# Conv pre-activation layer on eight cores: partition maximum by TensorE, raw odd columns, warm-up matmuls, last stores on two queues

## The chip, the cores and the metric

The kernel runs on all 8 cores of one Trainium2 chip. Each core takes two of the 16 images and works alone; weights are the same for all. The metric is device time in microseconds of the slowest core. The median of three runs before the change is 345.12 us (344.56 to 345.38).

## What is computed

The input `x` is (16, 64, 192, 192) in fp32. It is normalised by groups of two channels. The first 16 channels ("att") go through a 13x13 convolution with fixed weights plus a 3x3 depthwise convolution whose kernel depends on the image; the other 48 ("idt") pass through. A 64x64 mix of channels, a bias and the input itself are added.

```python
z = _gn(x)                                   # groups of two channels
F_att, F_idt = z[:, :16], z[:, 16:]
pooled = F_att.mean(axis=(2, 3))
h1 = gelu(pooled @ w1.T + b1)
k = (h1 @ w2.T + b2).reshape(B, 16, 3, 3)    # one 3x3 kernel per image and channel
out = concat([conv13x13(F_att, lk_filter) + depthwise3x3(F_att, k), F_idt], axis=1)
return x + einsum('bchw,oc->bohw', out, fusion_w) + fusion_b
```

## The kernel before

**Tiling.** An image is cut into 6 stages of 32 rows, so a core has stages 0 to 11 (`S = 12`, `T = 6`). The 3x3 kernel is added into the middle blocks of the 13x13 weights, so the convolution is one set of matmuls. Each fp32 operand is split into a high and a low fp16 part (`w_hi`, `w_lo`, `z_hi`, `z_lo`) and three products are summed. The convolution along columns is done from three column sets: `XE` and `XO`, in which the odd columns are subtracted, and `XS`, the odd columns themselves. Stages 0 and 1 are multiplied directly (`multiply_direct`, L1145: 16 weight blocks x three column sets x three products = 144 matmuls each); stages 2 to 11 use nine smaller products `k` = 0 to 8 (`PRODUCTS`, L82).

**Before the first matmul.** SP loads the first image's att channels in six chunks (L425) and the raw rows of stage 0 (`load_raw`, L343), then the weights: `wf` (L429), whose landing `mid_loaded` counts, `ef` (`edge_loaded`, L432) and `m_base`. ScalarE's queue loads constants, the filter for its maximum, the other half of the raw rows, `taps` and the second part of the constants (L573 to L577). VectorE takes statistics of each chunk (`chunk_statistics`, L758). A scale for the weights comes from two maxima over all partitions: VectorE reduces along the free axis into `mags` (L959), GpSimd reduces over partitions (`partition_all_reduce`, L556), and VectorE makes `wscale` of it (L965 to L970, `scale_ready`). Group sums over partitions are small matmuls (L1086, L1091). `att_scales_of` (L792) gives the scale and shift of the normalisation and `pw1`, the input of the small network.

**Order written out by hand.** Each engine runs the list of its block from top to bottom. For stage 0, ScalarE normalises the right copy of the columns (`normalise`, L583), copies the odd columns into `zx` (`odd_columns`, L597), takes the high parts (`direct_high`, L609) and scales the weights (`scaled`, L579). VectorE normalises the other copy (`normalise_rest`, L860), subtracts (`direct_columns`, L869) and makes low parts (`direct_low` for z, L874; `low_of` for weights, L819). GpSimd adds the two column parities of the weights into the `XS` set (L558, L560) and adds row pairs into `eab` and `wab` (L563, L564); from stage 2 on it does `differences` (L491) and `split_low` (L522). PE starts on `z_ready` 1 and `static_low` 2 (L1208), and its blocks for `XE` and `XO` wait for `z_rest` (L1214).

**The image's other channels.** VectorE takes statistics of twelve x tiles (`tile_statistics`, L764) between other work; `BEFORE` (L152) says ahead of which tile it joins the results of stages 0 and 1 (`join_direct`, L878). `x_mean_of` ends them. In stage 2 PE, VectorE and ScalarE pass the group sums on in turn (`x_group_of` after product 1, `x_all_of` after 2, `x_bias_of` after 5; `x_root_of`, L664; `x_mix_of`, L846, writes the mixing weights `wx`). Then the outputs of earlier stages can be mixed: `fusions` (L114) lays eight units of `fuse` (L1180) behind products 5 to 8 of stage 2, and VectorE evacuates each (`evacuate`, L922). In the same stage VectorE takes the six chunks of the next image (`A_CHUNKS`, L153), and PE needs their mean (`att_mean`) in stage 3.

**SP's queue.** It holds all loads and stores in one order. `load_raw` of stage 1 waits for both normalisations of stage 0 (L347), later ones for `z_cols`. The x tiles of slots 4 to 6 wait for the first image's chunk statistics, those from slot 7 on for the fifth low weight (L446), since their slots hold the chunks and `ef` until then. Behind the last `fuse` SP stores the last two tiles, four DMAs each (L473 to L477).

## Time and profile before

| | before |
|---|---|
| median of 3 runs | 345.12 us |
| profiled execution | 346.21 us |
| its span, slowest core (core 6) | 344.4 us |
| spans of the other cores | 341.6 to 343.2 us |
| PE busy | 300.0 us (87%) |
| VectorE, ScalarE, GpSimd busy | 60%, 48%, 40% |
| HBM read and written | 36.26 and 18.87 MB |

The span is the time from the first to the last instruction of a core; some 1.8 us of the execution lie outside it. Rows of a timeline give start and duration in microseconds; several like instructions in a row are merged ("x2"), and the duration then is that of all. PE is TensorE's matmul, PEld its weight load, DVE VectorE, ACT ScalarE, POOL GpSimd, SPq and ACTq the queues that issue DMAs. The bracket gives the engine's idle time before an instruction and what released it; "issue" is a wait for nothing that the profile shows. Some buffers share memory with the x tiles, so `ef`, `eab` and the first image's chunks appear as `xr`.

### The profile page before, as it was taken

How to read it: one execution, taken by the hardware profiler on the slowest of the kernel's cores; microseconds unless marked ns; L12 is line 12 of the kernel's file. 1: busy time of each engine (PE TensorE's matmuls, PEld its weight loads, DVE VectorE, ACT ScalarE, POOL GpSimd, SP SyncE). 2: the span in 40 equal slices, each digit the busy share in tenths (PEclk: the TensorE clock that was granted, in tenths of full speed). 3: DMA queues.
4: the chain of work that ended last, by engine and by line, in shares of the span. 5: the costliest groups of instructions: out<-in, count | busy, mean ns of one | idle time of the engine just before them, and what ended most of it. 6: DMA issues, size and time to landing. Idle time of an engine off the chain costs nothing.

```text
span 344.4 us, 6758 instructions; the slowest of 8 cores (341.6 to 344.4 us)
## 1 busy us (share of the span) xinstructions
PE 300.0 (87%) x2670; PEld 246.9 (72%) x2670; DVE 208.4 (60%) x406; ACT 165.5 (48%) x194; POOL 138.4 (40%) x85
## 2 busy tenths in 40 slices
PE   0020799999999889999999999999999999999990
PEld 0020355555988768878988888999888888888870
DVE  2657989999578365475468788423543543443371
ACT  1017975393876451850862945749376061050020
POOL 3005052638735433597435661575533714000000
PEclk9999999999999999999999999999999999999998
DMA  7997994899527785599699999594058553443446
GB/s 165 260 288 129 205 193 81 149 220 225 72 58 198 187 160 146 151 205 226 185 203 182 263 199 239 146 181 61 2 138 208 138 135 96 116 129 103 116 114 183
DMA packets 42271, 55.58 MB, mean 161 GB/s; under 512 B 4352, under 2 KB 40192, under 8 KB 42240
## 3 DMA queue, kind: packets, MB, share of 16 engines
q1 hardware_dynamic: 41344, 54.09, 70.8%
q10 hardware_dynamic: 896, 1.06, 1.2%
q8 instruction: 21, 0.34, 0.5%
q14 instruction: 10, 0.08, 0.1%
HBM read 36.26 MB, written 18.87 MB: 160 GB/s over the span
## 4 chain that ended last, share of the span: by engine, by line
PE 84%; DMA 4%; DVE 4%; issue 3%; SPq 2%; POOL 1%; ACT 0%; DVEq 0%; ACTq 0%
PE conv L1127 51%; PE fus L1199 18%; PE conv L1153 12%; DMA wf<-in_wbase 4%; PE fus L1153 2%; DVE w_lo L820 1%; SPq L334 1%; DVE xr L932 1%; DVE a_stats L761 1%; POOL wf L558 1%; SPq L356 0%; PE conv L1199 0%; DVE y L910 0%; ACT w_hi L581 0%; SPq L430 0%
## 5 line engine op out<-in xcount | busy, mean ns | idle before, releaser
L1127 PE MATMUL conv<-z_hi,w_lo 128*128 128x192 f16 (+1 forms) x720 | 177.9, 247 | 0.0
L1127 PE MATMUL conv<-z_lo,w_hi 128*128 128x192 f16 (+1 forms) x720 | 177.9, 247 | 0.0
L1127 PE MATMUL conv<-z_hi,w_hi 128*128 128x192 f16 (+1 forms) x720 | 177.8, 247 | 0.0
L645 ACT ACTIVATE xr<-y 32x384 f32<-32x384 f32 x92 | 50.6, 549 | 111.5 <-DVE y L910 101.0
L1127 PEld LDWEIGHTS conv<-z_lo,w_hi 128*128 128x128 f16 x720 | 70.3, 98 | 12.4 <-issue 12.4
L1127 PEld LDWEIGHTS conv<-z_hi,w_hi 128*128 128x128 f16 x720 | 70.5, 98 | 7.4
L932 DVE SCALAR_TENSOR_TENSOR xr<-fus,bias,rest 128x384 f32<-128x384 f32 x94 | 56.7, 613 | 30.2 <-PE fus L1199 29.5
L1199 PE MATMUL fus<-xr,wx 128*128 128x384 f32 x188 | 72.1, 496 | 1.8 <-DVE xr L932 1.8
L1127 PEld LDWEIGHTS conv<-z_hi,w_lo 128*128 128x128 f16 x720 | 70.3, 98 | 0.0
L594 ACT ACTIVATE z_f<-z_f,shf,scl 64x2112 f32<-64x2112 f32 (+2 forms) x30 | 50.7, 1704 | 2.1 <-DVE shf L796 1.5
L768 DVE BATCH_NORM_STATS2 x_stats<-xr 96x6 f32<-96x512 f32 x72 | 43.6, 673 | 0.0
L1199 PEld LDWEIGHTS fus<-xr,wx 128*128 128x128 f32 x188 | 31.2, 190 | 12.6 <-issue 2.9
L526 POOL TENSOR_TENSOR z_lo<-zx,z_hi 128x735 f16<-128x735 f32 x10 | 16.6, 1657 | 57.4 <-ACT z_hi L627 57.4
L494 POOL TENSOR_TENSOR zx<-z_f,zx 128x539 f32<-128x539 f32 x10 | 16.0, 1600 | 52.3 <-ACT zx L607 52.2
L1153 PE MATMUL conv<-z_hi,w_hi 128*128 128x384 f16 (+1 forms) x80 | 27.3, 341 | 10.4 <-DVE w_lo L820 10.4
L499 POOL TENSOR_TENSOR zd<-zx 128x735 f32<-128x735 f32 x20 | 33.4, 1692 | 0.8
L910 DVE SCALAR_TENSOR_TENSOR ab<-conv,cscale,s 128x192 f32<-128x192 f32 x20 | 8.3, 417 | 40.8 <-ACT s L636 28.1
L526 POOL TENSOR_TENSOR z_lo<-zd,z_hi 128x735 f16<-128x735 f32 x20 | 32.5, 1647 | 0.0
L910 DVE SCALAR_TENSOR_TENSOR y<-conv,cscale,y 128x192 f32<-128x192 f32 x40 | 15.8, 412 | 20.6 <-PE conv L1127 20.5
L1153 PE MATMUL conv<-z_lo,w_hi 128*128 128x384 f16 (+1 forms) x80 | 27.2, 340 | 0.0
L1153 PE MATMUL conv<-z_hi,w_lo 128*128 128x384 f16 (+1 forms) x80 | 27.2, 340 | 0.0
L1153 PEld LDWEIGHTS conv<-z_hi,w_hi 128*128 128x128 f16 x80 | 8.1, 101 | 16.3 <-issue 11.4
(119 smaller groups left out, 248.5 us busy)
## 6 DMA issues: line engine op xcount, KB each, us to landing
xr<-in_x SPq DMA_DIRECT2D x60, 288.0 KB, 7.7
out<-xr SPq DMA_DIRECT2D x48, 288.0 KB, 3.6
rest<-in_x SPq DMA_DIRECT2D x48, 96.0 KB, 2.8
out<-xr SPq DMA_DIRECT2D x48, 96.0 KB, 3.6
z_f<-in_x SPq DMA_DIRECT2D x32, 132.0 KB, 7.5
xr<-in_x SPq DMA_DIRECT2D x6, 384.0 KB, 11.1
att_in<-in_x SPq DMA_DIRECT2D x6, 384.0 KB, 9.2
xr<-in_wbase SPq DMA_DIRECT2D x1, 1024.0 KB, 16.7
```

What stands on the lines that cost most here:

```text
L334: eng.dma_start(chunk(image, k), att_v[image, k, 0:ATT].rearrange("c g n -> (c g) n")).then_inc(att_loaded[k], 16)
L494: engine.tensor_tensor(zx[:, XE, :, :], z_f[:, s % 2, :, 0:ZC:4], odd, ALU.subtract)
L499: last = engine.tensor_tensor(zd[:, j, :, :, :], zx[:, :, 2 * j:2 * j + 2 * ZR - 1:2, :], zx[:, :, 1:ZI:2, :], ALU.subtract)
L526: last = engine.tensor_tensor(z_lo[:, s % 2, j, :, :, :], at, z_hi[:, s % 2, j, :, :, :], ALU.subtract)
L594: last = nc.scalar.activation(dst, src, ACT.Identity, bias=shift, scale=scale)
L645: last = nc.scalar.activation(dst, src, ACT.Copy)
L768: last = nc.vector.bn_stats(x_stats[0:XIDT, 3 * (index % TILES) + h, :], xr[0:XIDT, n % R, 512 * h:512 * h + 512])
L910: nc.vector.scalar_tensor_tensor(out=dst, in0=in0, scalar=cscale[:, 0:1], in1=src, op0=ALU.mult, op1=ALU.add).then_inc(post, 1)
L932: nc.vector.scalar_tensor_tensor(out=xr[:, load_of(i) % R, cols], in0=fused(g), scalar=bias[:, image:image + 1], in1=rest[:, i % 2, cols], ...
L1127: ins = nc.tensor.matmul(dst[:, :, n0:n1], w, z[:, par, j, e, p:p + NR, n0 + m:n1 + m], start=(first and i == 0 and n == 0), stop=(last an ...
L1153: ins = nc.tensor.matmul(dst[:, :, n0:n1], w, z[:, e, by:by + NQ, n0 + m:n1 + m], start=(first and i == 0 and n == 0), stop=(last and i == ...
L1199: nc.tensor.matmul(fused(g), wx[:, image, :], xr[:, n % R, HALF * (u % TA):HALF * (u % TA) + HALF], start=True, stop=True).then_inc(fuse_d ...
```

## The change

- **Partition maximum.** GpSimd's all-reduce goes. PE turns `mags` (128x2) into two rows with a unit matrix, VectorE takes the maximum of each row and puts the two on a diagonal, PE spreads them over the partitions with the ones matrix, and VectorE copies them out. VectorE does this between chunks 4 and 5.
- **Loads.** `wf` is loaded ahead of SP's half of the raw rows. `taps` and the second constants move from ScalarE's queue to SP's, behind the weights. `load_raw(4)` moves ahead of the next image's chunks.
- **Stage 0.** VectorE makes the odd columns itself from raw rows (`normalise_odd`) into a `zx` that GpSimd has cleared. Weight scalings and their low parts come ahead of the normalised rest, and the `XE` and `XO` columns after `z_ready`.
- **GpSimd** waits for the last low part of stage 1 (`z_rest` 4) before `eab` and `wab`. The low part of `eab` moves behind the third x tile.
- **Warm-up.** After `hidden_of(0)` PE multiplies 11 fp32 matrices of 128x128 whose result nobody reads.
- **Stages 1 and 2.** `join_direct(0)` comes one tile earlier, `join_direct(1)` is split in two; in stage 2 the steps of the x statistics move to products 3, 4 and 6, the root to product 4, and the first fusion to product 6.
- **Last stores.** SP and ScalarE's queue take half of them each.

```diff
--- before.py
+++ after.py
@@ -90,7 +90,7 @@
...
-CONST = (("ag", 128), ("az", 128), ("ac", 128), ("ones", 128), ("w1", HID), ("b1", HID), ("w2", NT * HID), ("b2", NT), ("delta", ATT),
+CONST = (("ag", 128), ("az", 128), ("ac", 128), ("ones", 128), ("w1", HID), ("b1", HID), ("w2", NT * HID), ("b2", NT), ("delta", ATT), ("unit", 128),
@@ -116,7 +116,7 @@
...
     n = FUSE_STEP[s % T] if s else 0
-    k0 = FUSE_FIRST if s % T == 2 else FUSE_LATER
+    k0 = 6 if s == 2 else FUSE_FIRST if s == T + 2 else FUSE_LATER
@@ -149,7 +149,9 @@
...
 EDGES = [s for s in range(S) if s % T in (0, T - 1)]
-BEFORE = 3, 7, 11
+BEFORE = 2, 7, 10, 11
+WARM = 11
+X_SLOTS = {2: (3, 4, 6), T + 2: (1, 2, 5)}
@@ -224,6 +226,7 @@
...
         magmax = sb("magmax", [128, 2])
+        magdiag = sb("magdiag", [128, 2])
@@ -249,6 +252,8 @@
...
         mags_ready = sem("mags_ready")
+        mags_turned = sem("mags_turned")
+        mags_top = sem("mags_top")
@@ -287,6 +292,7 @@
...
         z_top = sem("z_top")
+        z_cleared = sem("z_cleared")
@@ -424,15 +430,17 @@
...
                 load_chunk(sp, 0, k)
-            load_raw(sp, 0, (1,))
...
                              .rearrange("p (b n) -> p b n", b=2)).then_inc(mid_loaded, 16)
+            load_raw(sp, 0, (1,))
...
                          wbase[:, 0:n_edge].rearrange("p (e n) -> p e n", e=2)).then_inc(edge_loaded, 16)
+            sp.dma_start(taps[:, :, :], tap.rearrange("p (n t) -> p n t", t=NT)).then_inc(taps_loaded, 16)
...
                          wbase[:, n_edge + n_base:n_edge + 2 * n_base]).then_inc(base_loaded, 16)
+            sp.dma_start(cst[:, MIX:NCONST], consts[:, MIX:NCONST]).then_inc(mix_loaded, 16)
@@ -445,12 +453,13 @@
...
                 load_x(n)
+            load_raw(sp, 4)
...
             for s in range(S):
-                if 0 < s < S - 3:
+                if 1 < s < S - 3:
@@ -470,10 +479,9 @@
...
-            last_tiles = range(TPS * (S - 1), TPS * S)
-            for i in last_tiles:
+            for i in range(TPS * (S - 1), TPS * S):
                 sp.wait_ge(out_ready, units_until(i))
-                for part, k, ch in idt_parts + att_parts:
+                for part, k, ch in (idt_parts[0], att_parts[0]):
@@ -552,14 +560,14 @@
...
             nc.gpsimd.memset(rest[0:XIDT, :, :], 0.0).then_inc(rest_cleared, 1)
-            pool.wait_ge(mags_ready, 1)
-            nc.gpsimd.partition_all_reduce(magmax[:, :], mags[:, :], 128, MAX).then_inc(mags_max, 1)
+            nc.gpsimd.memset(zx[:, XS, :, :], 0.0).then_inc(z_cleared, 1)
...
             pool.wait_ge(mids_ready, 1)
+            pool.wait_ge(z_rest, 4)
@@ -573,8 +581,6 @@
...
             load_raw(act, 0, (0,))
-            act.dma_start(taps[:, :, :], tap.rearrange("p (n t) -> p n t", t=NT)).then_inc(taps_loaded, 16)
-            act.dma_start(cst[:, MIX:NCONST], consts[:, MIX:NCONST]).then_inc(mix_loaded, 16)
@@ -670,21 +676,21 @@
...
             att_root_of(0)
-            normalise(0, 0)
-            odd_columns(0)
-            act.wait_ge(z_mid, 1)
-            direct_high(0, XS)
...
             scaled(w_hi[:, JB, :, 0, 1, :], wf[:, :, 3, :], static_high)
-            act.wait_ge(z_cols, 1)
-            direct_high(0, XE)
-            direct_high(0, XO)
+            normalise(0, 0)
+            act.wait_ge(z_mid, 1)
+            direct_high(0, XS)
...
             scaled(w_hi[:, JA, :, 1, :, :], ef[:, :, 0:4:2, :], static_high)
+            act.wait_ge(z_left, 1)
+            direct_high(0, XE)
+            act.wait_ge(z_cols, 1)
+            direct_high(0, XO)
@@ -693,14 +699,15 @@
...
             direct_high(1, XS)
-            for ix in (1, 0):
-                normalise(2, ix)
+            normalise(2, 1)
+            act.wait_ge(z_left, 2)
+            direct_high(1, XE)
             act.wait_ge(z_cols, 2)
-            direct_high(1, XE)
             direct_high(1, XO)
+            normalise(2, 0)
+            share_direct(0)
...
             scaled(w_hi[:, JAB, :, 1, :, :], eab, static_high)
-            share_direct(0)
@@ -722,10 +729,12 @@
...
                         share(s)
-                    if k == 2 and t == 2:
-                        x_root_of(image)
+                    if s == T + 2 and k == 2:
+                        x_root_of(1)
...
                         att_root_of(1)
+                    if s == 2 and k == 4:
+                        x_root_of(0)
@@ -740,6 +749,10 @@
...
             place(S - 1, 1)
+            for i in range(TPS * (S - 1), TPS * S):
+                act.wait_ge(out_ready, units_until(i))
+                for part, k, ch in (idt_parts[1], att_parts[1]):
+                    store_part(act, i, part, k, ch)
@@ -857,9 +870,17 @@
...
+            def normalise_odd():
...
+                dve.wait_ge(raw_loaded[0], 64)
+                dve.wait_ge(z_cleared, 1)
+                for ix, a, b, r0, r1 in normalise_jobs(0):
+                    last = nc.vector.tensor_scalar(zx[a:b, XS, r0:r1, 1 - ix:MW - ix], z_f[a - 64 * ix:b - 64 * ix, 1, r0:r1, 5 - 2 * ix:5 - 2 * ix + 4 * NW - 3:4],
+                                                   scl[a - 64 * ix:b - 64 * ix, 0:1], shf[a - 64 * ix:b - 64 * ix, 0:1], ALU.mult, ALU.add)
+                last.then_inc(z_mid, 1)
...
-                dve.wait_ge(raw_loaded[0], 64)
@@ -875,10 +896,10 @@
...
-            def join_direct(s):
+            def join_direct(s, columns=range(2)):
...
                 dve.wait_ge(shared_out, s + 1)
-                for e in range(2):
+                for e in columns:
@@ -957,33 +978,38 @@
...
             link(nc.vector.tensor_reduce(mags[:, 0:1], lk_all[:, :], AX.X, ALU.max, apply_absolute_value=True), mags_ready)
-            for k in range(4, CHUNKS):
-                chunk_statistics(0, k)
-            att_mean_of(0)
...
+            chunk_statistics(0, 4)
+            dve.wait_ge(mags_turned, 1)
+            link(nc.vector.tensor_reduce(magmax[0:2, 0:1], fus[0:2, 0, 0:128], AX.X, ALU.max))
+            link(nc.vector.tensor_scalar(magdiag[0:2, :], c("unit")[0:2, 0:2], magmax[0:2, 0:1], float(NPOS), ALU.mult, ALU.mult), mags_top)
             dve.wait_ge(mags_max, 1)
+            link(nc.vector.tensor_copy(magmax[:, :], fus[:, 1, 0:2]))
...
             link(nc.vector.tensor_scalar(wcap[:, :], wcap[:, :], TINY, None, ALU.max))
+            chunk_statistics(0, 5)
+            att_mean_of(0)
...
             att_scales_of(0)
-            normalise_rest()
-            direct_columns(0, XE)
-            direct_low(0, XS, z_ready)
-            kernel_pre(0)
-            direct_columns(0, XO)
+            normalise_odd()
...
             low_of(w_lo[:, JB, :, 0, 1, :], w_hi[:, JB, :, 0, 1, :], wf[:, :, 3, :], static_low)
+            kernel_pre(0)
+            direct_low(0, XS, z_ready)
+            normalise_rest()
+            dve.wait_ge(z_norm, 2)
+            direct_columns(0, XE)
+            direct_columns(0, XO)
...
             direct_low(0, XO, z_rest)
-            kernel_of(0)
...
             low_of(w_lo[:, JA, :, 1, :, :], w_hi[:, JA, :, 1, :, :], ef[:, :, 0:4:2, :], static_low)
+            kernel_of(0)
@@ -1000,16 +1026,17 @@
...
             direct_low(1, XO, z_rest)
-            dve.wait_ge(static_high, 5)
-            low_of(w_lo[:, JAB, :, 1, :, :], w_hi[:, JAB, :, 1, :, :], eab, static_low)
...
                     join_direct(0)
+                if n == BEFORE[0] + 1:
+                    dve.wait_ge(static_high, 5)
+                    low_of(w_lo[:, JAB, :, 1, :, :], w_hi[:, JAB, :, 1, :, :], eab, static_low)
...
                     mids_low_of(0, JAB)
-                if n == BEFORE[2]:
-                    join_direct(1)
+                if n in BEFORE[2:]:
+                    join_direct(1, (n - BEFORE[2],))
@@ -1044,8 +1071,8 @@
...
                         add_product(s, 4)
-                        if t == 2:
-                            x_bias_of(image)
+                        if s == T + 2:
+                            x_bias_of(1)
@@ -1062,6 +1089,8 @@
...
                             place_rest(1)
+                    if s == 2 and k == 6:
+                        x_bias_of(0)
@@ -1201,9 +1230,16 @@
...
             nc.tensor.matmul(small[:, 16:16 + HID], c("ones"), abs1[:, :], start=True, stop=True).then_inc(bound_sum, 1)
+            pe.wait_ge(mags_ready, 1)
+            nc.tensor.matmul(fus[0:2, 0, 0:128], mags[:, :], c("unit"), start=True, stop=True).then_inc(mags_turned, 1)
+            pe.wait_ge(mags_top, 1)
+            nc.tensor.matmul(fus[:, 1, 0:2], c("ones")[0:2, :], magdiag[0:2, :], start=True, stop=True).then_inc(mags_max, 1)
...
             hidden_of(0)
+            pe.wait_ge(scale_ready, 1)
+            for n in range(WARM):
+                nc.tensor.matmul(fus[:, 1, 0:128], c("ag"), c("ones"), start=True, stop=True)
@@ -1230,8 +1266,8 @@
...
                     whole(s, k)
-                    if t == 2 and k in (1, 2, 5):
-                        {1: x_group_of, 2: x_all_of, 5: x_bias_of}[k](image)
+                    if t == 2 and k in X_SLOTS[s]:
+                        (x_group_of, x_all_of, x_bias_of)[X_SLOTS[s].index(k)](image)
@@ -1291,6 +1327,7 @@
...
         "fb": fb[cc][:, None],
+        "unit": np.eye(128, dtype=np.float32),
```

## Rows read from the trace of the kernel before

**Rows 1.** The page: busy time of the engines over the span, and TensorE's granted clock in 40 slices

```profile
PE 300.0 (87%) x2670; PEld 246.9 (72%) x2670; DVE 208.4 (60%) x406; ACT 165.5 (48%) x194; POOL 138.4 (40%) x85
...
PEclk9999999999999999999999999999999999999998
```

**Rows 2.** The cores: span and mean granted clock

```profile
core 0: 343.2 us, clock 0.995
...
core 6: 344.4 us, clock 0.996
```

**Rows 3.** The chain of work that ended last, core 6: start, us, what

```profile
7.17 14.60 DMA wf<-in_wbase
21.77 7.84 issue
```

**Rows 4.** Timeline of core 6: start, us, engine, line, op, out<-in, [idle before <-releaser]

```profile
15.92 0.38 POOL L556 PARTITION_ALL_REDUCE magmax<-mags  x1 [12.54 <-DVE mags L959]
...
21.84 1.02 PE L1091 MATMUL small<-a_st,cst 128*128 128x4 f32 x4 [0.63 <-DVE a_st L786]
...
24.60 0.16 DVE L796 SCALAR_TENSOR_TENSOR shf<-small,scl 128x1 f32<-128x1 f32 x1
...
24.86 2.40 ACT L594 ACTIVATE z_f<-z_f,shf,scl 64x1728 f32<-64x1728 f32 x2 [1.49 <-DVE shf L796]
...
25.25 1.66 DVE L865 TENSOR_SCALAR z_f<-z_f,scl,shf 64x1728 f32<-64x1728 f32 x2
...
27.28 1.75 SPq L356 DMA_DIRECT2D z_f<-in_x  x4
...
28.47 1.13 DVE L871 TENSOR_TENSOR zx<-z_f,zx 128x539 f32<-128x539 f32 x1 [1.56 <-ACT zx L607]
...
29.51 0.71 DVE L876 TENSOR_TENSOR z_lo<-zx,z_hi 128x539 f16<-128x539 f32 x1
...
31.32 3.10 POOL L560 TENSOR_TENSOR xr<-xr 128x1024 f32<-128x1024 f32 x1
...
32.41 3.75 DVE L820 SCALAR_TENSOR_TENSOR w_lo<-wf,wscale,w_hi 128x768 f16<-128x768 f32 x2 [0.15 <-ACT w_hi L581]
...
36.31 0.48 PE L1153 MATMUL conv<-z_hi,w_hi 128*128 128x384 f16 x1 [10.44 <-DVE w_lo L820]
```

**Rows 5.** Timeline of core 0, same columns

```profile
23.55 0.16 DVE L796 SCALAR_TENSOR_TENSOR shf<-small,scl 128x1 f32<-128x1 f32 x1
...
25.48 1.25 POOL L558 TENSOR_TENSOR wf<-wf 128x512 f32<-128x512 f32 x1 [9.30 <-issue]
...
31.75 1.94 DVE L820 SCALAR_TENSOR_TENSOR w_lo<-wf,wscale,w_hi 128x768 f16<-128x768 f32 x2
...
33.83 0.48 PE L1153 MATMUL conv<-z_hi,w_hi 128*128 128x384 f16 x1 [9.02 <-DVE w_lo L820]
```

**Rows 6.** Timeline of core 6, PE alone, where its pace changes

```profile
41.36 0.33 PE L1153 MATMUL conv<-z_lo,w_hi 128*128 128x384 f16 x1
41.52 0.33 PE L1153 MATMUL conv<-z_hi,w_lo 128*128 128x384 f16 x1
```

**Rows 7.** Core 6, around stage 2: GpSimd, chain, ScalarE, VectorE, PE's waits

```profile
76.63 4.64 POOL L526 TENSOR_TENSOR z_lo<-zd,z_hi 128x735 f16<-128x735 f32 x2
...
86.29 4.03 PE conv L1127 x48
...
93.99 1.28 ACT L666 ACT_TABLE_LOAD   x1
...
96.88 0.35 DVE L852 SCALAR_TENSOR_TENSOR wx<-cst,x_rstd 128x128 f32<-128x128 f32 x1
...
PE small L1086 <- DVE a_st L781: 1.1, 1, 1.1
```

**Rows 8.** Core 6, the end: chain and timeline

```profile
335.83 5.84 SPq L327 DMA_DIRECT2D out<-xr  x8
...
336.48 0.62 DVE xr L932
```


## The prediction

> **What bounds the kernel now.** I read the page first, then the cores, then the chain of waits, and only then the timelines. The page gives PE 87% of the span and no other engine over 60% [rows 1]. So a gain must come from the stretches in which PE has nothing to do. The chain has three of them. From 0 to 36.31 us PE waits for its first weights; from 36.31 to 336.48 us it works almost without a break; after the last evacuation (337.10 us) 7.3 us of stores are left [rows 3, 4, 8]. In the first stretch the chain names a DMA into `wf` that lands at 21.77 us and then 7.84 us of "issue" before GpSimd adds the two halves of `wf` [rows 3]. GpSimd's instruction before that is the all-reduce at 15.92 us [rows 4]. So the reader is to see that neither data nor VectorE holds it: something after the all-reduce does. On core 0 the same sum begins at 25.48 us and PE at 33.83 us, so the length of this gap varies from core to core [rows 5].
>
> **The start.** Removed: the all-reduce and what follows it. Then GpSimd's sum waits for its data alone. It landed at 21.77 us; two raw loads now come behind it and two more loads leave the other queue, so I take 20 us. The sum ends by 21.8 us, long before anyone wants it. Added: two fp32 TensorE products, a reduction, a scaling and a copy on VectorE. A product pair costs 0.5 to 0.6 us (four instructions took 1.02 us [rows 4]). This round of about 2 us stands between chunks 4 and 5, where VectorE mostly waits for the chunk's data; less is loaded ahead of that chunk, so I take the statistics' chain 0.9 us earlier, with bounds 0 and 1.5. `att_scales` then comes at 23.9 us in place of 24.76 [rows 4].
>
> From there the path is VectorE's. Pooled values 0.45 us. The odd columns from raw rows: four instructions, two of 432 elements and two of 48, source stride four. At the rate of the strided subtraction (539 elements in 1.13 us [rows 4]) the large ones cost 0.9 us and all four 2.1 us; were they as fast as contiguous ones, 1.0 us. I take 2.1, since that row has the same stride. Two `low_of` take 1.94 us on core 0 [rows 5], but 3.75 us on core 6, where GpSimd's `ef` sum of 3.10 us ran beside them [rows 4]. The `ef` sum now falls into just this stretch, as its weights land later than `wf`; I charge one such block, 1.8 us, bounds 0 and 2.4. Then `kernel_pre` 0.2, the low half of the odd columns 0.71 [rows 4] and 0.15 to PE. Sum: 23.9 + 0.45 + 2.1 + 1.94 + 1.8 + 0.2 + 0.71 + 0.15 = 31.2 us for PE's start, bounds 29 and 32. ScalarE is not late: its two scalings (about 1.8 us) and `normalise` (2.40 us [rows 4]) end near 28. Core 6 gains 5.1 us. Core 0 has its scales 1.05 us earlier (23.55 against 24.60 [rows 4, 5]), so it starts at 30.1 and gains 3.7.
>
> **Warm-up and the next block.** In the profile 16 starts from 36.31 to 41.36 us are 0.316 us apart, and after that 0.16 [rows 4, 6]: the 1.2 GHz level, then the 2.4 GHz level, though the row of granted clock shows full speed [rows 1]. That costs 16 x 0.15 = 2.4 us. The eleven fp32 products (22 instructions at some 0.21 us apart, from four in 1.02 us less the tail of the last) take 4.7 us, from about 25 to 29.7, and end before PE is wanted; were they 0.33 each, they would hold PE until 32.2. So the first block of 12 matmuls can run in 2.0 us. But the even columns are now made only after the odd ones: `normalise_rest` 1.66, two subtractions 1.13 each and one low half 0.71 [rows 4], that is 4.6 us after PE's start, whereas before they were ready in time. Before, the second block began 3.84 us after the start with 0.45 us of slow clock left in it, 4.3 in all; now it begins at 4.6. Warm-up and late columns nearly cancel: 0.3 us lost (bounds 0 lost and 2.3 lost).
>
> **Waits that are added or moved.** SP's queue: `load_raw` of stage 1 waits for both normalisations. It was issued at 27.28 us [rows 4]; it goes out at about 33, and all x loads of slots 1 to 6 behind it. The first of these is wanted by VectorE's statistics after 50 us, so it costs nothing. The last x tiles (slots 7 to 9) hang on the fifth low weight, which now stands behind two tiles of statistics and `join_direct(0)`: near 63 us. By adding up VectorE's work, `x_mean` then ends about 54 us after PE's start. The new place of `x_group` (after product 3) is at 58, so 4 us are spare. GpSimd: `eab` and `wab` wait for the last low half of stage 1, and `differences(2)` and `split_low(2)` are queued behind them. GpSimd ended the latter at 81.27 [rows 7], 45 us after PE's start; by adding up it is 46 to 48 now, and PE wants it at 50. That is hidden with 2 us to spare, and if it isn't, each us is a us of PE. In return VectorE's mid weights are no longer blocked by these sums.
>
> In stage 2 (PE began it at 86.29 us) the statistics of x are used later. `wx` was written at 96.88 to 97.23 us, 10.9 us after the start of the stage [rows 7]. Now ScalarE has two placements, a split and a normalisation (2.2 us each) and a table load (1.28 us [rows 7]) ahead of the root, so `wx` comes 14.3 us after the stage's start, and fusions begin one product later. VectorE then has the same work as before (some 14 us: eight evacuations, six chunks, five products) in less time before `att_mean(1)`, for which PE already waited 1.1 us [rows 7]. It would be ready 28.4 to 29.7 us after the stage's start, against 26.9 before. I charge 1.7 us, bounds 0 and 3.
>
> **The last stores.** SP issues eight DMAs in 5.84 us from 335.83 us, that is until 341.67, and 2.7 us after that the span ends [rows 2, 8]. With four on each queue issue takes about 2.9 us, and cannot be done before the last tile's data: two at 335.83 and two from 337.3 to 338.8. The end is then 4.5 us after the last evacuation rather than 7.3: 2.8 us saved. If each issue is slower with both queues at work it is 2.0; if the transfers are the limit, 0. The Trainium skill speaks against this part (DMA: Bandwidth & Descriptors, "Issuing engines are not separate DMA queues"): a second issuing engine saves only issue time, "which is usually small relative to the DMA itself". By that rule the gain would be near 0; the row shows issue as the longer part here, and decides.
>
> **Sum.** Core 6: span 344.4 - 5.1 + 0.3 + 1.7 - 2.8 = 338.5. Core 0: 343.2 - 3.7 + 0.3 + 1.7 - 2.8 = 338.7 [rows 2]. The slowest core's span falls from 344.4 to 338.7, by 5.7 us; the profiled execution from 346.21 to 340.5. That execution is 1.1 us above the median 345.12, as its core 6 had the longest gap on GpSimd. With this gap gone the cores differ less, so of the 1.1 I give back most: 339.5.
>
> **The rivals.** (a) PE's clock falls back. Between the first block and the second PE idles for 2.6 us. If that returns it to 1.2 GHz, up to 2.4 us are paid after all: 341.6. For it: before the first block it idled for 10.4 us and started slow; against: after the idle 1.1 us in stage 3 there was no slow stretch. In the Trainium skill (TensorE: Matmul & The Clock Gate, "HAM oscillation — how this bites in real kernels") it is idle time between bursts that brings the lower clock back, which is this rival's mechanism. Chance 0.12. (b) The start is better than charged: the `ef` sum misses `low_of` and stage 2 loses nothing, 339.5 - 1.8 - 1.0 = 336.7. Chance 0.15. (c) The gap on GpSimd isn't the all-reduce's but that of the first addition, which then keeps its place: PE starts as now, and only the stores gain, 345.1 - 2.8 + 0.5 = 342.8. For it: "issue" names no cause. Against: the memsets ahead of the all-reduce had no such gap, and the data were there 7.84 us before its end. Chance 0.06. (d) The transfers limit the tail: 342.3. Chance 0.06. (e) Slower: the x tiles behind the fifth low weight. If they arrive so late that `x_mean` misses `x_group`, PE stands in stage 2. It decides from 4 us of delay, eats the whole gain at 10, and at 12 us the time is 347. For it: SP's queue is strictly ordered, and one wait holds all loads behind it; against: by the sum the loads go out at 63 us. Chance 0.03. The forecast has 0.58.
>
> **The numbers.** 339.5 is the likeliest case's. Its bounds, start at 29 to 32 us and stage 2 from 0 to 3 us, give 336.7 to 342; with (a) and (b) inside, 336.5 to 342.3 leaves out (c), half of (d), (e) and the ends of the bounds, under 0.2. A measurement of this kernel can tell about 0.2%, 0.7 us, from no change. Faster by over 0.2%: all but (e) and a worse (c), 0.95; within 0.2%: 0.02; slower: 0.03.
>
> **What would show it.** The sum of `wf` on GpSimd begins by 22 us on every core, and the cores' starts of PE lie within 2 us. PE starts at 30 to 31 us with matmuls 0.16 us apart and idles 2 to 3 us ahead of the second block. The wait for `att_mean(1)` grows from 1.1 us, with a wait for an evacuation in stage 2 before it. The span ends 4 to 5 us after the last evacuation. A start at 33 us or later, or a PE idle in stage 2 over 4 us, would make the forecast wrong.

## The result: slower by 2%, and where the profile shows it

The median after the change is 352.44 us (4 runs, 351.89 to 353.32) against 345.25 us of the kernel before on the same chip (4 runs, 344.56 to 345.59): ratio 1.0213, 95% interval 1.0196 to 1.023. Forecast was 339.5. Now and then the cores of one die run at a lower granted clock for a whole execution, which makes it some per cent longer; medians and ratios here leave such executions out.

| | before | after |
|---|---|---|
| profiled execution | 346.21 us | 352.14 us |
| slowest core's span | 344.4 (core 6) | 350.3 (core 7) |
| first convolution matmul, median of the cores | 34.2 us | 29.8 us |
| from there to the span's end, median of the cores | 308.1 us | 317.4 us |

So the gain at the start is there, 4.4 us, and 9.3 us go later. The page and the cores after the change:

```profile
PE 307.5 (88%) x2696; PEld 253.4 (72%) x2696; DVE 203.3 (58%) x413; ACT 164.4 (47%) x193; POOL 137.2 (39%) x85
...
PEclk9999999998998999999999999999999999999996
...
core 1: 346.1 us, clock 0.992
...
core 6: 345.6 us, clock 0.990
core 7: 350.3 us, clock 0.983
```

PE is busier by 7.5 us than in [rows 1], of which the warm-up is 4.6; the row `PEclk` has a dip that [rows 1] don't have. The start, core 7 (timeline; start, us, engine, line, op, out<-in, idle before and its releaser):

```profile
20.30 1.26 POOL L565 TENSOR_TENSOR wf<-wf 128x512 f32<-128x512 f32 x1 [16.43 <-DMA wf<-in_wbase]
24.01 2.34 POOL L567 TENSOR_TENSOR xr<-xr 128x1024 f32<-128x1024 f32 x1 [2.45 <-DMA xr<-in_wbase]
...
24.82 1.55 DVE L813 TENSOR_SCALAR pw<-cst,pooled 128x8 f32<-128x8 f32 x1
26.41 2.07 DVE L878 TENSOR_SCALAR zx<-z_f,scl,shf 64x432 f32<-64x432 f32 x4
28.52 1.95 DVE L833 SCALAR_TENSOR_TENSOR w_lo<-wf,wscale,w_hi 128x768 f16<-128x768 f32 x2
...
26.88 4.63 PE L1242 MATMUL fus<-cst 128*128 128x128 f32 x22
31.35 0.34 PE L1182 MATMUL conv<-z_hi,w_hi 128*128 128x384 f16 x1
...
35.85 0.34 PE L1182 MATMUL conv<-z_hi,w_hi 128*128 128x384 f16 x1 [2.33 <-DVE z_lo L897]
```

GpSimd's sum of `wf` is now released by its data, at 20.30 us here and at 17.3 to 20.3 on the eight cores, where before it stood in "issue" for 9.3 us on core 0 and began at 29.6 us on core 6 [rows 3, 5]. PE starts 5.0 us earlier than in [rows 4]. Then SP's queue, ScalarE, VectorE, GpSimd and PE of core 7 ahead of stage 2:

```profile
33.01 1.74 SPq L362 DMA_DIRECT2D z_f<-in_x  x4
34.80 3.05 SPq L413 DMA_DIRECT2D xr<-in_x  x6
37.89 2.37 SPq L362 DMA_DIRECT2D z_f<-in_x  x4
...
54.02 2.15 ACT L600 ACTIVATE z_f<-z_f,shf,scl 64x2112 f32<-64x2112 f32 x1 [6.05 <-DMA z_f<-in_x]
...
56.89 1.35 DVE L897 TENSOR_TENSOR z_lo<-zx,z_hi 128x539 f16<-128x539 f32 x2 [5.14 <-ACT z_hi L616]
58.41 3.45 POOL L571 TENSOR_TENSOR xr<-xr 128x1536 f32<-128x1536 f32 x1 [32.06 <-DVE z_lo L897]
...
81.07 3.11 POOL L534 TENSOR_TENSOR z_lo<-zd,z_hi 128x735 f16<-128x735 f32 x2
...
84.23 0.26 PE L1156 MATMUL conv<-z_hi,w_hi 128*128 128x192 f16 x1 [2.78 <-POOL z_lo L534]
```

The chain reads backwards: PE waits 2.78 us for GpSimd's last low part, which ends at 84.18; GpSimd had begun `eab` only at 58.41, behind VectorE's last low part of stage 1; that waited 5.14 us for ScalarE, which had stood 6.05 us in `normalise(2)` for raw rows. These had been issued at 37.89, behind the x tiles of slots 1 to 3. They landed at 54.00 us; before the change they were issued at 32.29 us and landed at 46.51 (core 6). Even that was just in time, as ScalarE of core 0 shows in the trace of the kernel before (on core 4 the same wait is 1.23 us):

```profile
46.77 2.16 ACT L594 ACTIVATE z_f<-z_f,shf,scl 64x2112 f32<-64x2112 f32 x1 [0.46 <-DMA z_f<-in_x]
```

Inside stage 2 (ScalarE, VectorE, PE of core 7):

```profile
99.03 1.28 ACT L672 ACT_TABLE_LOAD   x1
100.33 0.20 ACT L672 ACTIVATE x_root<-x_var 96x1 f32<-96x1 f32 x1
...
101.68 0.35 DVE L865 SCALAR_TENSOR_TENSOR wx<-cst,x_rstd 128x128 f32<-128x128 f32 x1
...
101.70 0.38 PE L1138 MATMUL small<-x_shift,cst 96*128 96x1 f32 x2 [1.37 <-DVE x_shift L863]
105.75 1.34 PE L1228 MATMUL fus<-xr,wx 128*128 128x384 f32 x2 [2.11 <-DVE xr L953]
```

`wx` is written 17.8 us after the stage's start (102.03 less 84.23), against 11.1 us before (97.23 less 86.13, where core 6 starts the first matmul of that stage); the forecast had 14.3. PE stands twice for VectorE. The end, chain and timeline of core 7:

```profile
342.29 0.62 DVE xr L953
...
341.64 4.09 SPq L333 DMA_DIRECT2D out<-xr  x4
341.65 4.15 ACTq L333 DMA_DIRECT2D out<-xr  x4
...
DMA to landing us min/median/max: 3.6/4.8/5.6
```

The last evacuation ends at 342.91 us and the span 7.4 us later, much as before (7.3) [rows 2, 8].

**The balance** of the slowest cores, after against before: start -5.0; wait ahead of stage 2 +2.8; from the start of stage 2 to the convolution matmul behind `att_mean(1)` in stage 3, 35.1 us (84.23 to 119.29) against 27.4 (86.13 to 113.48), +7.7; the rest +0.4, of which 0.3 lie between PE's start and stage 2 and 0.1 behind the last evacuation. Together +5.9 us, which is 350.3 less 344.4.

### The profile page after: what moved, and what is told of

The parts are those of the page before. It is cut to its first block, busy times and chain, and to the rows that moved or that the text cites. A ratio compares the mean times of both kernels' runs of the same rounds, so it can differ in the third digit from the quotient of the medians.

```text
span 350.3 us, 6815 instructions; the slowest of 8 cores (345.6 to 350.3 us)
## 1 busy us (share of the span) xinstructions
PE 307.5 (88%) x2696; PEld 253.4 (72%) x2696; DVE 203.3 (58%) x413; ACT 164.4 (47%) x193; POOL 137.2 (39%) x85
## 4 chain that ended last, share of the span: by engine, by line
PE 64%; DVE 5%; POOL 3%; ACT 3%; issue 1%; DVEq 0%; ACTq 0%
PE conv L1156 46%; PE fus L1228 17%; POOL z_lo L534 1%; ACT z_f L600 1%; DVE a_stats L774 1%; DVE xr L953 1%; POOL zd L507 1%; DVE y L931 1%; POOL zx L502 0%; POOL zx L503 0%; ACT z_hi L633 0%; PE conv L1228 0%; ACT L672 0%; ACT zx L613 0%; DVE vprod L828 0%
## 5 line engine op out<-in xcount | busy, mean ns | idle before, releaser
L1156 PEld LDWEIGHTS conv<-z_hi,w_hi 128*128 128x128 f16 x720 | 71.2, 99 | 10.5 <-POOL z_lo L534 3.2
L953 DVE SCALAR_TENSOR_TENSOR xr<-fus,bias,rest 128x384 f32<-128x384 f32 x94 | 56.6, 613 | 31.9 <-PE fus L1228 29.8
L507 POOL TENSOR_TENSOR zd<-zx 128x735 f32<-128x735 f32 x20 | 36.2, 1829 | 0.8
L534 POOL TENSOR_TENSOR z_lo<-zd,z_hi 128x735 f16<-128x735 f32 x20 | 31.0, 1570 | 0.0
L1182 PE MATMUL conv<-z_hi,w_hi 128*128 128x384 f16 (+1 forms) x80 | 26.2, 328 | 2.3 <-DVE z_lo L897 2.3
L1182 PE MATMUL conv<-z_lo,w_hi 128*128 128x384 f16 (+1 forms) x80 | 26.2, 328 | 0.0
L1182 PE MATMUL conv<-z_hi,w_lo 128*128 128x384 f16 (+1 forms) x80 | 26.2, 328 | 0.0
L931 DVE SCALAR_TENSOR_TENSOR y<-conv,cscale,ab 128x384 f32<-128x384 f32 x20 | 12.3, 616 | 11.5 <-PE conv L1156 10.8
```

Of the source, the lines that this page charges most:

```text
L507: last = engine.tensor_tensor(zd[:, j, :, :, :], zx[:, :, 2 * j:2 * j + 2 * ZR - 1:2, :], zx[:, :, 1:ZI:2, :], ALU.subtract)
L534: last = engine.tensor_tensor(z_lo[:, s % 2, j, :, :, :], at, z_hi[:, s % 2, j, :, :, :], ALU.subtract)
L931: nc.vector.scalar_tensor_tensor(out=dst, in0=in0, scalar=cscale[:, 0:1], in1=src, op0=ALU.mult, op1=ALU.add).then_inc(post, 1)
L953: nc.vector.scalar_tensor_tensor(out=xr[:, load_of(i) % R, cols], in0=fused(g), scalar=bias[:, image:image + 1], in1=rest[:, i % 2, cols], ...
L1156: ins = nc.tensor.matmul(dst[:, :, n0:n1], w, z[:, par, j, e, p:p + NR, n0 + m:n1 + m], start=(first and i == 0 and n == 0), stop=(last an ...
L1182: ins = nc.tensor.matmul(dst[:, :, n0:n1], w, z[:, e, by:by + NQ, n0 + m:n1 + m], start=(first and i == 0 and n == 0), stop=(last and i == ...
```

## The experiments

The theories: (A) the raw rows of stage 2 land late and delay everything behind; (B) the new places of stage 2's steps cost it; (C) the lower clock is the loss; (D) GpSimd's new wait is. The kernel before measured 345.38, 345.83 and 345.07 us in the three groups of runs (the first four runs below; the next four; the last two), and each ratio is taken against its own group's. As PE's start differs by some 3 us between cores and runs, I also give "the rest": the span less PE's start, median of the eight cores (before 308.1, after 317.4).

**One queue for the last stores.** All eight on SP again, the rest as after the change.

```diff
-                for part, k, ch in (idt_parts[0], att_parts[0]):
+                for part, k, ch in idt_parts + att_parts:
...
-            for i in range(TPS * (S - 1), TPS * S):
-                act.wait_ge(out_ready, units_until(i))
-                for part, k, ch in (idt_parts[1], att_parts[1]):
-                    store_part(act, i, part, k, ch)
```

> The changed kernel with SP alone issuing the last eight stores. Theory 'issue bounds the tail' (the one behind my forecast): the end of the span moves from 7.4 us after the last evacuation to over 9, so the time rises by 2 to 3 us to about 355. Theory 'the second queue saves nothing, as each issue takes about twice as long with both at work and the transfers land later': the tail stays at 7.3 +- 0.4 us and the time within 0.5 us of 352.4.

Measured 352.46 us, 1.0212 [1.0171, 1.0253]; rest 318.3. That is the same time as with two queues. Its slowest core (timeline, and the summary of these stores):

```profile
341.34 5.84 SPq L333 DMA_DIRECT2D out<-xr  x8
...
L333 SPq DMA_DIRECT2D out<-xr x8: 316/512/1355, 341.3 to 346.4; - x8
...
DMA to landing us min/median/max: 2.7/3.5/3.9
```

With two queues issue ends 4.16 us after the first store instead of 5.84; but one issue takes 0.9 us in the median (898 and 932 ns on the two queues) instead of 0.51, and a landing 4.8 us instead of 3.5, at most 5.6 instead of 3.9. The 1.7 us saved in issue are lost in the transfers. Over the eight cores the tail behind the last evacuation is 6.6 to 7.6 us with two queues (median 7.0) and 7.2 to 7.5 us with one (median 7.3): 0.3 us on a typical core, none on the slowest.

**Stage 2's steps in their old places.**

```diff
-X_SLOTS = {2: (3, 4, 6), T + 2: (1, 2, 5)}
+X_SLOTS = {2: (1, 2, 5), T + 2: (1, 2, 5)}
...
-    k0 = 6 if s == 2 else FUSE_FIRST if s == T + 2 else FUSE_LATER
+    k0 = FUSE_FIRST if s % T == 2 else FUSE_LATER
...
-                    if s == T + 2 and k == 2:
-                        x_root_of(1)
...
-                    if s == 2 and k == 4:
-                        x_root_of(0)
+                    if k == 2 and t == 2:
+                        x_root_of(image)
```

(`x_bias_of` likewise.)

> The changed kernel with stage 2's steps of the x statistics back in their old places (x_group after product 1, x_all after 2, x_bias and the first fusion after 5, the root at product 2), all else as changed. Theory 'the loss sits in the new places in stage 2' : PE's waits for x_shift (1.4 us) and for the first evacuation (2.1 us) and the slow clock behind them go, time about 347. Theory 'GpSimd's late split_low(2) is the cause, and the statistics run late behind it': x_mean ends 6 us after the stage's start, so x_group after product 1 waits 2 us, ScalarE's root is late anyway, and the time falls by under 2 us, 350.5 to 352.5.

Measured 347.59 us, 1.0059 [1.0029, 1.0089]; rest 314.3. So B holds a part, some 3 to 5 us, and the wait ahead of stage 2 stays (4.19 us on the slowest core).

**Raw rows of stage 2 ahead of the x tiles.** One line moved on SP's queue.

```diff
                 if n == 1:
                     load_raw(sp, 1)
+                    load_raw(sp, 2)
                 if n == R - 6:
-                    load_raw(sp, 2)
```

> The changed kernel with the raw rows of stage 2 loaded ahead of the x tiles of slots 1 to 3 instead of behind them. Theory 'raw rows of stage 2 land late (54.0 us), which delays z_rest 4, GpSimd's eab and with it split_low(2)': the rows land near 45, ScalarE's wait of 6.05 us and VectorE's of 5.14 us go, split_low(2) ends near 79, PE doesn't wait for it and keeps the fast clock at the start of stage 2; time 352.4 - 2.8 - 1.7 - about 1 = 347, at least below 348.5. Theory 'the late step is GpSimd's own wait or its work': the rows land early but split_low(2) ends within 1.5 us of 84 and the time stays above 351.

Measured 345.49 us, 1.0003 [0.9986, 1.0019]; rest 310.9. This line is worth 7 us. Slowest core (core 3), ScalarE, GpSimd, ScalarE's root, VectorE's `wx` and PE:

```profile
47.89 2.16 ACT L600 ACTIVATE z_f<-z_f,shf,scl 64x2112 f32<-64x2112 f32 x1
...
53.10 3.44 POOL L571 TENSOR_TENSOR xr<-xr 128x1536 f32<-128x1536 f32 x1 [26.90 <-DVE z_lo L897]
...
74.46 3.13 POOL L534 TENSOR_TENSOR z_lo<-zd,z_hi 128x735 f16<-128x735 f32 x2
...
93.76 0.20 ACT L672 ACTIVATE x_root<-x_var 96x1 f32<-96x1 f32 x1
...
95.11 0.35 DVE L865 SCALAR_TENSOR_TENSOR wx<-cst,x_rstd 128x128 f32<-128x128 f32 x1
...
99.19 0.88 PE L1228 MATMUL fus<-xr,wx 128*128 128x384 f32 x2 [1.99 <-DVE xr L953]
```

`normalise(2)` no longer waits, `eab` begins at 53.1 us, the last low part ends at 77.6, and PE waits for none of it. Of 7 us only 2.8 were that wait: ScalarE and VectorE came into stage 2 later too. The root is done 12.8 us after the stage's start (81.18 us) instead of 16.3 (100.53 less 84.23). `wx` is then written at 95.46 us, 14.3 after the stage's start, and 13.2 to 14.3 on the eight cores: the 14.3 of the forecast holds once the rows are on time.

**GpSimd's wait for `z_rest` 4 taken out**.

```diff
-            pool.wait_ge(z_rest, 4)
```

> The changed kernel without GpSimd's wait for the last low half of stage 1 ahead of eab and wab (as in the kernel before). Theory 'the wait puts split_low(2) late': eab starts near 45.6 instead of 58.4, GpSimd is through with it by 53, and split_low(2) is then set by odd_columns(2); PE's wait of 2.8 us at stage 2 and the slow clock behind it go, time about 348. The rival 'without the wait these sums block VectorE's mid low weights as before (7.4 us for two instead of 1.95)': these end near 54 and direct_columns(1) slip by 5 us, GpSimd's later chain hardly moves and PE stands for the inner blocks of stage 0 (wanted near 52): time above 351.

Measured 348.55 us, 1.0088 [1.0062, 1.0113]; rest 314.8. On the slowest core (core 6), timeline of GpSimd and PE's waits:

```profile
45.30 3.44 POOL L570 TENSOR_TENSOR xr<-xr 128x1536 f32<-128x1536 f32 x1 [19.41 <-DVE wf L1018]
...
64.31 2.22 POOL L502 TENSOR_TENSOR zx<-z_f,zx 128x539 f32<-128x539 f32 x1 [11.48 <-ACT zx L612]
...
PE conv L1181 <- DVE w_lo L832: 2.4, 1, 2.4
```

GpSimd then has 11 us to spare for ScalarE, and PE waits 2.4 us for low weights of stage 0 instead, since the sums run beside VectorE's low parts. Without the wait the time is 3.9 us shorter, so D holds a part too; but the rows moved ahead give 7.0 us with the wait in place. The late rows act through it, and not through it alone.

**Both, rows first and old places.** Edits of the second and third kernel together.

> The changed kernel with two edits together: the raw rows of stage 2 ahead of the x tiles, and stage 2's statistics steps in their old places. Theory 'two independent faults, GpSimd late by the raw rows and VectorE late by the new places in stage 2': each edit alone gave 7 and 5 us, of which some 2 us is the same slow clock, so together 352.4 - 7 - 5 + 2 = 342, faster than the kernel before by about 1%. Rival 'both edits remove one and the same loss': no better than the raw rows alone, 345.5.

Measured 343.16 us, 0.9923 [0.9905, 0.9941]: faster than both kernels. Rest 309.4. The two edits alone gave 4.9 and 7.0 us, together 9.3: they share some 2.6. With the rows on time, the new places cost 345.49 less 343.16, 2.3 us; these two were measured in different groups, and by the ratios it is 2.8 us, by the rest 1.5.

**Rows first, new places, only the root ahead of `normalise(4)`.** `x_root_of(0)` at product 3 instead of 4.

> The changed kernel with the raw rows of stage 2 ahead, the new places in stage 2 kept, but ScalarE's root put ahead of its first normalisation of stage 4 (2.2 us). Theory 'ScalarE's queue ahead of the root makes wx late, and the first evacuation stands behind it': wx comes some 1.5 to 2 us earlier, PE's wait of 2.0 us for the first evacuation goes to about zero and with it the slow clock after it; time 342 to 343.5. Rival 'fusing at once behind product 6, with two chunks of statistics ahead of the evacuation on VectorE, is the cause': the wait stays above 1.5 us and the time at 345.

Measured 344.06 us, 0.9943 [0.9921, 0.9965]; rest 310.1. The root's place holds about half or more of the new places' cost: 1.4 of 2.3 us by the medians, 0.8 of 1.5 by the rest. The runs spread from 342.53 to 344.88 us, so it can't be told more closely.

**The TensorE maximum alone,** put into the kernel before.

```diff
-            nc.gpsimd.partition_all_reduce(magmax[:, :], mags[:, :], 128, MAX).then_inc(mags_max, 1)
...
+            nc.tensor.matmul(fus[0:2, 0, 0:128], mags[:, :], c("unit"), start=True, stop=True).then_inc(mags_turned, 1)
+            pe.wait_ge(mags_top, 1)
+            nc.tensor.matmul(fus[:, 1, 0:2], c("ones")[0:2, :], magdiag[0:2, :], start=True, stop=True).then_inc(mags_max, 1)
```

> The kernel before with one part of the change alone: the partition maximum by TensorE and VectorE instead of GpSimd's all-reduce. Theory 'the gap on GpSimd belongs to the all-reduce': the sum of wf starts within 1 us of its landing (21 to 22 us) on every core; the scalings then come right behind the odd columns on ScalarE, PE starts at 33 to 34.5 us on all cores, and the slowest core gains 1.5 to 2.5 us: 343 to 344.5. Rival 'the gap is that of GpSimd's first addition': it still begins at 25 us or later and the time stays at 345.3.

Measured 345.44 us, 0.9983 [0.9969, 0.9997]: 0.4 to 0.6 us, less than the 1.5 to 2.5 us expected. The gap is gone (GpSimd, core 6), so it was the all-reduce's; PE's start came only from 33.8 to 36.3 down to 32.5 to 34.7 us.

```profile
21.09 1.26 POOL L559 TENSOR_TENSOR wf<-wf 128x512 f32<-128x512 f32 x1 [17.69 <-DMA wf<-in_wbase]
```

**No warm-up,** on the fastest kernel: `WARM = 0`.

> As the run with both edits, but with no warm-up matmuls. Theory 'the late even columns hide the warm-up': the first 12 matmuls run 0.32 us apart (3.8 us instead of 2.0) inside the 4.6 us until the second block can start, and only matmuls after that in the slow clock cost; PE's wait ahead of the second block falls from 2.3 to about 0.5 us and the time rises by 0 to 1 us. Rival 'the warm-up is worth its full 2.4 us': the time rises by 2 us or more.

Measured 343.35 us, 0.9925 [0.9906, 0.9944], no difference; rest 308.5 against 309.4. PE's first block there, core 5 (first rows, and the second block):

```profile
32.23 0.48 PE L1178 MATMUL conv<-z_hi,w_hi 128*128 128x384 f16 x1 [6.49 <-DVE z_lo L895]
32.50 0.52 PE L1178 MATMUL conv<-z_lo,w_hi 128*128 128x384 f16 x1
32.82 0.52 PE L1178 MATMUL conv<-z_hi,w_lo 128*128 128x384 f16 x1
...
36.69 0.34 PE L1178 MATMUL conv<-z_hi,w_hi 128*128 128x384 f16 x1 [0.52 <-DVE z_lo L895]
```

The first 12 matmuls are 0.32 us apart, and the wait for the even columns shrinks from 2.33 to 0.52 us: slow matmuls and idle time fill the same 4.5 us. And with the warm-up the granted clock falls to the 1.2 GHz level in the second block on two of the eight cores (1 and 2); without it, it does so on none.

**PE kept busy ahead of stage 2.** 14 fp32 products whose result nobody reads, to keep the clock up; the rest as after the change.

```diff
+                if s == 2:
+                    for n in range(14):
+                        nc.tensor.matmul(fus[:, 1, 0:128], c("ag"), c("ones"), start=True, stop=True)
                 pe.wait_ge(z_ready, s + 1)
```

> The changed kernel with 14 fp32 products of 128x128 (28 instructions, some 3 us at the fast clock, their result unread) put ahead of PE's wait for the z parts of stage 2, where it idles 2 to 3.5 us. GpSimd's part is as late as before. Theory 'the idle itself brings the slow clock at the start of stage 2': the matmuls of stage 2's first products stay 0.083 us apart, the 3.4 us at 0.16 us are gone, and the time falls by 1.5 to 1.8 us to about 350.8. Rival 'the slow stretch has another cause (such as the load of the other cores)': it stays where it is and the time doesn't fall.

Measured 352.98 us, 1.0238 [1.0222, 1.0255], no gain. The products did what they were for. First windows of core 7 after the change (stretch, us, PE busy and matmuls, clock, DMA share, GB/s), then the same with the products, and that core's waits:

```profile
84.00:90.00 6.00, 5.77 (x50) 0.72 1.12 229
104.00:110.00 6.00, 4.25 (x25) 0.72 0.56 146
```

```profile
80.08 3.29 PE L1268 MATMUL fus<-cst 128*128 128x128 f32 x28
...
84.00:90.00 6.00, 6.00 (x74) 1.00 1.08 261
104.00:110.00 6.00, 5.32 (x29) 0.72 0.58 164
...
100.62 0.38 PE L1138 MATMUL small<-x_shift,cst 96*128 96x1 f32 x2 [2.94 <-DVE x_shift L863]
```

The first slow stretch was there on cores 2, 3, 5, 6 and 7 and is gone on all of them, but PE of core 7 now waits 2.94 us for `x_shift` instead of 1.37: it comes 17.4 us after the stage's start either way. On cores 1, 2 and 5 the added products hold PE 1.6 to 2.4 us beyond GpSimd's last low part, and `x_shift` comes 15.2 to 16.0 us after that later start: it doesn't follow PE. Core 1 after the change shows the same without any edit: its clock is 1.00 throughout, its stage 2 starts at 81.79, and

```profile
99.28 0.38 PE L1138 MATMUL small<-x_shift,cst 96*128 96x1 f32 x2 [3.01 <-DVE x_shift L863]
```

17.5 us later. Its rest is 316.2 us (346.1 less 29.89), 8 us over before without one slow matmul there. So C is not the main loss. It has a share: the two cores with both slow stretches in stage 2 (3 and 7) have a rest of 318.9 us, the two with none there (1 and 4) 316.3, and the four with one (0, 2, 5, 6) 316.8 to 317.9. That is a comparison of cores in one execution, not an experiment.

**GpSimd's wait on the middle weights instead,** on the fastest kernel.

```diff
-            pool.wait_ge(z_rest, 4)
+            pool.wait_ge(mids_low, 2)
```

> The kernel with the raw rows of stage 2 ahead and stage 2's old places, and GpSimd's wait ahead of eab moved from the last low half of stage 1 to the second mid low weight, so that eab starts near 48.5 instead of 53. Theory 'GpSimd is no longer the bound there': split_low(2) ends some 4 us earlier with nobody waiting, the time stays within 0.5 us of 343.2. Rival 'the sums now block VectorE's columns and low halves of stage 1': two to three of its instructions take up to 3.4 us instead of 1.1, z_ready of stage 1 comes near 57, and the time rises by 1 us or more.

Measured 345.77 us, 1.0013 [0.9991, 1.0035]; rest 310.1 against 309.4. So it is slower than the fastest kernel, by 2.6 us, and the rival has it. VectorE of the slowest core (core 0), its columns and low parts of stage 1:

```profile
48.11 5.31 DVE L890 TENSOR_TENSOR zx<-z_f,zx 128x539 f32<-128x539 f32 x2
...
53.72 4.80 DVE L895 TENSOR_TENSOR z_lo<-zx,z_hi 128x539 f16<-128x539 f32 x3
```

GpSimd's two sums run from 48.37 to 56.69 us. On the slowest core of the fastest kernel (core 1), where they come later, the same VectorE groups take 2.21 and 1.98 us. So VectorE is 5.9 us later, and in stage 2 PE waits 1.9 to 2.3 us for `x_st` on every core, where it waited 0.3 to 1.2 on five cores and not at all on three. On the slowest core the clock is 0.60 and 0.55 in the two stretches of 2 us behind that wait. Why the runs came out 2.6 us higher when the profiled rest differs by 0.7 is open.

## Why the prediction was wrong, step by step

**The start: right in sum.** Forecast for core 6 of before: PE at 31.2 us; the slowest core has 31.35, though it is core 7 now, and by the median of the cores the start moved by 4.4 us. The sum of `wf` by 22 us, the odd columns in 2.1 (2.07), the warm-up 4.7 (4.63). One part was off in its place: `low_of` took 1.95 us without being blocked, but GpSimd's sum of `ef` at 24.01 fell on VectorE's `pw`, which took 1.55 us where it takes 0.23 on every core before, and ends as the sum does (26.37 and 26.35). So the block was 1.3 us instead of 1.8 and was charged to a later instruction. The sign that the cores' starts lie within 2 us failed: they lie between 28.5 and 31.4 us.

**Warm-up and the next block: right in sum.** The block's matmuls are 0.17 us apart, and the second begins 4.50 us after the first (forecast 4.6). On core 7 the matmuls stay 0.17 us apart after 2.33 us idle. But rival (a), that the clock falls back, came true on some cores. Core 0 after the change, PE behind the same idle time:

```profile
34.28 0.34 PE L1182 MATMUL conv<-z_hi,w_hi 128*128 128x384 f16 x1 [2.33 <-DVE z_lo L897]
...
35.51 0.52 PE L1182 MATMUL conv<-z_lo,w_hi 128*128 128x384 f16 x1
35.83 0.52 PE L1182 MATMUL conv<-z_hi,w_lo 128*128 128x384 f16 x1
```

From 35.4 to 38.8 us its granted clock is 0.5, the 1.2 GHz level, and the matmuls are 0.32 us apart. In the changed kernel the late rows hide this: core 0 waits 0.44 us ahead of stage 2 where six of the others wait 2.4 to 3.5 and core 1 2.0. With the rows first they no longer do. There the clock falls back on cores 1, 2, 4 and 6, and these reach stage 2 51.6 us after PE's start, the other four 49.6 to 50.0: some 2 us, near the 2.4 us of the rival. Part of it comes back in stage 2, since the other engines catch up meanwhile: at the convolution matmul behind `att_mean(1)` they are 0.5 to 0.9 us behind cores 5 and 7, and 0.8 to 1.0 us ahead of 0 and 3. What the forecast's own sum already had, that warm-up and late columns cancel, the kernel without warm-up showed: the warm-up brings nothing.

**"The first of these is wanted by VectorE's statistics after 50 us, so it costs nothing": the step that failed.** I followed SP's queue past the move of `load_raw` of stage 1 and looked at the x tiles behind it alone. Behind them stand the raw rows of stage 2, and ScalarE wants these at 48 us. They landed 6 us later, and the trace of before already had ScalarE waiting 0.46 us for them on core 0: this load had no slack to lose. The next step had the right guard ("hidden with 2 us to spare, and if it isn't, each us is a us of PE") on a sum that took VectorE's work and not the loads: GpSimd's last low part was due 46 to 48 us after PE's start and came at 52.8 (84.18 less 31.35). With the rows first it came at 46.0 (77.59 less 31.57). This one step cost 7.0 of the 13 us between forecast and result, 2.8 of them as the wait ahead of stage 2 and the rest inside the stage, whose charge rested on the engines arriving in time.

**Stage 2: right size with the rows on time.** 1.7 us forecast with bounds 0 and 3; the pair of kernels that differ in this alone gives 2.3. The place was off: the forecast had the wait for `att_mean(1)` grow from 1.1 us, and it is 1.07 us on every core. With the rows on time the loss is PE's wait for the first evacuation, 0.9 to 2.0 us, on two cores (0 and 3) with a slow stretch behind it. In the changed kernel the stretch lost 7.7, since ScalarE's backlog came on top: the root waits behind two placements, a split and a `normalise` on a queue already late.

**The last stores: wrong.** I put 2.8 us, and 0 was rival (d) with 0.06. Measured: the tail 7.4 us against 7.3, and two queues against one makes no difference (352.44 and 352.46). The price taken from [rows 8] was the time of eight issues alone; that each issue and each landing gets longer when two queues run was my bound, not my value. The Trainium skill (DMA: Bandwidth & Descriptors, "Issuing engines are not separate DMA queues") has the rule that I let the row overrule, that a second issuing engine saves only issue time. The run agrees in its net: 1.7 us less issue, 1.7 us more for the longest landing, and 352.44 against 352.46 us.

**Rival (e)** had the right queue, and the right kind of loss, with the wrong load: it watched the x tiles behind the fifth low weight. What I took for 0.03 was the chance of one late load, not of any load on that queue.

**The sum.** The forecast's terms were -5.1, +0.3, +1.7 and -2.8; the profile has -5.0, +0.3, +2.8 +7.7 and +0.1, so the miss is 8.8 us in the rows' step and stage 2 and 2.9 in the stores. The forecast also took off 1.0 us because the cores would differ less; their spans now differ by 4.7 us (345.6 to 350.3) against 2.8 before, and the median is no lower than the profiled execution. What was left, the fastest kernel, took the change's start with rows first and old places: 2.7 us better than before. The other parts of the change (the halves of `join_direct`, `load_raw(4)`, the moved constants) were run only together with the rest.

## What to carry to other kernels

Where a DMA moves behind a later wait, list every load that stands behind it on that queue up to the next wait, with the time at which each is first used; the one that hurts is not the first in the queue but the one with the least slack, and its price is not only the wait that one sees but the backlog on the engines behind it. A second queue for stores pays only where the transfers have room: read issue and landing times together. When work moves to another time on one engine, look at what it then runs beside: GpSimd's sums cost VectorE 5.9 us in one place. And before a slow clock is repaired, see what is late next. A load whose user already waits for it in the trace, however shortly, has no slack.

## What the runs showed that I had not expected

- The time from the start of stage 2 to `x_shift` is 17.4 to 17.5 us on all eight cores after the change, with PE at 1.2 GHz in part of it or at 2.4 GHz throughout. A chain through ScalarE and GpSimd sets it (on core 7 `normalise(3)` from 79.53 us, GpSimd's differences to 91.9, then ScalarE without a gap to the root at 100.33), so matmuls at half rate cost nothing in that stretch.
- Two queues that store at the same time: an issue takes 0.90 and 0.93 us in the median instead of 0.51, a landing 4.8 instead of 3.5.
- After 2.33 us idle behind a block at the 2.4 GHz level the granted clock fell to the 1.2 GHz level within the next block on some cores and not on others of the same execution (core 0 and core 7 after the change).
- After an all-reduce GpSimd's next sum began 9.3 to 13.5 us later on the cores of before; without it the sum began with its data. Where only this was changed, the sum began at 19.7 to 21.6 us instead of 25.5 to 29.6, and PE's start came 1 to 2 us earlier, as VectorE was the next to be late.
